# Attention normalisation moved from VectorE to ScalarE and GpSimd, weight rounding to GpSimd, and two prefetched weight buffers made one

### Which function is being tuned?

```python
# x, ctx: [32, 128, 512]; 8 heads of 16 features; softmax over 512 keys
x = x + attention(layernorm(x), ctx, ctx)
# softmax(q k / 4) @ v per head, q, k, v = [d, m] slices of 16 rows
# then, over 4096 tokens of 512 features, with 2 experts (w_fc [2,2048,512], w_proj [2,512,2048]):
logits = layernorm(x) @ w_router.T
h = layernorm(x) @ w_fc[e].T
y = square(where(h >= 0, h, 0.5 * h)) @ w_proj[e].T
x = x + y[top expert] * softmax(logits)[top expert]
```

### What does the change do?

ScalarE now copies the turned attention outputs (272 of 512 columns) to `o_raw`; GpSimd raises the row sums to the power -1 (16 columns) and multiplies. The turned outputs go to `a_bank` instead of `v_bank`, after steps 0 and 4 instead of 0 and 6. The rounding of both weight blocks moves from ScalarE to GpSimd, ahead of GpSimd's subtraction. Bank indices now run on across iterations. `w_buf1` is allocated in the second stage, so the first chunk of down weights loads there instead of in iterations 20 to 27.

```diff
-        V_ORDER = [... range(NCH + (s in (0, 2, 4, 6)))]
-        A_ORDER = [... range(GH + (s in (1, 3, 5, 6)))]
+        V_ORDER = [... range(NCH + (s in (2, 4)))]
+        A_ORDER = [... range(GH + (s in (0, 1, 3, 4, 5, 6)))]
...
             def split_weights(it, w):
-                pool.wait_ge(w_rounded[w], it + 1)
+                pool.wait_ge(a_read, a_through(it, 2 * w + 1, MORE))
                 wait(pool, w_stored[w], 16 * it)
+                pool.tensor_copy(w_parts[w][:, HI, :, :], w_raw[w][:, :, :]).then_inc(w_rounded[w], 1)
+                pool.wait_ge(w_rounded[w], it + 1)
                 pool.tensor_tensor(w_parts[w][:, LO, :, :], ..., ALU.subtract).then_inc(w_split[w], 1)
+            def normalise(it, s, b, g):
+                pool.wait_ge(a_read, a_through(it, s, MORE))
+                pool.tensor_tensor(rsum[:, g, :, :], o_raw[:, g, :, :, DH],
+                                   minus[:, :].unsqueeze(2).to_broadcast([P, NCH, GH]), ALU.pow).then_inc(rsum_done[g], 1)
+                pool.wait_ge(rsum_done[g], b + 1)
+                if g == 0 and b > 0:
+                    pool.wait_ge(v_filled, v_through(b, 2, MORE))
+                pool.tensor_tensor(o_norm[...], o_raw[:, g, :, :, 0:DH], rsum[...], ALU.mult).then_inc(norm_done[g], 1)
...
             def step(it, r):          # GpSimd
                 if has(it):
                     values(it, it, 1, r)
+                if has(it - 1):
+                    normalise(it, 0, it - 1, 1)
                 if has(b):
                     power(rstd1[:, :], mv1[:, 1:2], ve1, mv1_done, ve1_done, rstd1_done, b)
                     # then bias1, which ScalarE's layer norm (qf, step 1) waits for
...
+                if has(it):
+                    normalise(it, 4, it, 0)
                 if has(it + 1):
                     values(it, it + 1, 0, (r + 1) % RING)
...
             def step(it, r):          # ScalarE
                     exps(it, s)
+                    if s == 0 and has(it - 1):
+                        take_turned(it, s, it - 1, 1)
+                    if s == 4 and has(it):
+                        take_turned(it, s, it, 0)
...
-                    if (s == 2 or s == 5) and has(it):
-                        round_weights(it, {2: 1, 5: 3}[s])
+            def take_turned(it, s, b, g):
+                sc.wait_ge(a_filled, a_through(it, s, MORE))
+                wait(sc, norm_done[g], b)
+                nc.scalar.activation(o_raw[:, g, :, :, :], <a_bank, columns 0:DH + 1 of each head>,
+                                     ACT.Copy).then_inc(a_read, 1)
...
-            def norm(it, s, b, g):    # VectorE
-                nc.vector.reciprocal(rsum[:, :, :], got[:, :, :, DH]).then_inc(rsum_done[g], 1)
-                nc.vector.tensor_tensor(o_norm[...], got[:, :, :, 0:DH], rsum[...], ALU.mult).then_inc(v_read, 1)
...
+            for e in range(NE):       # SyncE, start of the second stage, after its first rows
+                load_down_chunk(0, e)
             for e in range(NE):
                 load_up_chunk(1, e)
```

More of the change, by code:

```diff
@@ L102, in build_program @@
         single_base = keep("single_base", [1, 1], I32)
-        w_buf = [keep("w_buf0", [P, NE * NCH * 2 * KC * P], F32R), keep("w_buf1", [P, NE * NCH * 2 * KC * P], F32R)]
+        w_buf = [keep("w_buf0", [P, NE * NCH * 2 * KC * P], F32R)]
         inner = ExitStack()
@@ L125, in build_program @@
         o_norm = sb("o_norm", [P, NCH, D], F32)
-        rsum = sb("rsum", [P, NCH, GH], F32)
+        o_raw = sb("o_raw", [P, NG, NCH, GH, DH + 1], F32)
+        rsum = sb("rsum", [P, NG, NCH, GH], F32)
+        minus = sb("minus", [P, 1], F32)
         row = sb("row", [P, RING, ROW], F32)
@@ L162, in sb2 @@
             return second.enter_context(nc.sbuf_tensor(name, shape, dt))
-        w_buf.append(sb2("w_buf2", [P, NE * NCH * 2 * KC * P], F32R))
+        w_buf += [sb2("w_buf1", [P, NE * NCH * 2 * KC * P], F32R), sb2("w_buf2", [P, NE * NCH * 2 * KC * P], F32R)]
         rows_in = sb2("rows_in", [P, SINGLES + 2 * PER, ROW], F32)
@@ L216, in build_program @@
         o_moved = [sem("o_moved0"), sem("o_moved1")]
+        o_turned = [sem("o_turned0"), sem("o_turned1")]
         rsum_done = [sem("rsum_done0"), sem("rsum_done1")]
+        norm_done = [sem("norm_done0"), sem("norm_done1")]
         stats2_done, mv2_done, ve2_done, rstd2_done = (
@@ L270, in build_program @@
         MORE = NCH
-        V_ORDER = [(s, j) for s in range(NQ) for j in range(NCH + (s in (0, 2, 4, 6)))]
-        A_ORDER = [(s, j) for s in range(NQ) for j in range(GH + (s in (1, 3, 5, 6)))]
+        V_ORDER = [(s, j) for s in range(NQ) for j in range(NCH + (s in (2, 4)))]
+        A_ORDER = [(s, j) for s in range(NQ) for j in range(GH + (s in (0, 1, 3, 4, 5, 6)))]
         def quad(it, s):
@@ L278, in v_exists @@
         def v_exists(it, s, j):
-            return has(score_unit(it, s, j)[0]) if j < MORE else has(it + {0: -1, 2: -1, 4: 1, 6: 0}[s])
+            return has(score_unit(it, s, j)[0]) if j < MORE else has(it + {2: -1, 4: 1}[s])
         def a_exists(it, s, j):
-            return has(quad(it, s)[0]) if j < MORE else has(it + {1: 0, 3: 0, 5: 3, 6: -1}[s])
+            return has(quad(it, s)[0]) if j < MORE else has(it + {0: -1, 1: 0, 3: 0, 4: 0, 5: 3, 6: -1}[s])
         def filled(order, exists, it, place):
@@ L302, in v_slot @@
             n = V_ORDER.index((s, j))
-            return v_bank[n % len(v_bank)], filled(V_ORDER, v_exists, it, n - len(v_bank) + 1)
+            return v_bank[(it * len(V_ORDER) + n) % len(v_bank)], filled(V_ORDER, v_exists, it, n - len(v_bank) + 1)
         def a_slot(it, s, j):
             n = A_ORDER.index((s, j))
-            return a_bank[n % len(a_bank)], filled(A_ORDER, a_exists, it, n - len(a_bank) + 1)
+            return a_bank[(it * len(A_ORDER) + n) % len(a_bank)], filled(A_ORDER, a_exists, it, n - len(a_bank) + 1)
         def flip_of_quad(n):
@@ L372, in chunk_ready @@
             n = item % 3
-            eng.wait_ge(chunk_loaded[n], 16 * ((PIECES if n < 2 else NE) + item // 3 * NE))
+            eng.wait_ge(chunk_loaded[n], 16 * ((PIECES if n == 0 else NE) + item // 3 * NE))
         def members(q):
@@ L454, in step @@
                     store_weights(it, 1)
-                if EARLY <= it < EARLY + 2 * PIECES:
+                if EARLY <= it < EARLY + PIECES:
                     n = it - EARLY
[L458 to L465, removed]
+                    sp.wait_ge(w_stored[0], 16 * it)
+                    e, k = n // NCH, n % NCH
+                    sp.dma_start(up_chunk(w_buf[0])[:, e, k, :, :, :].rearrange("p w k n -> p (w k n)").bitcast(F32),
+                                 up_t[e, k]).then_inc(chunk_loaded[0], 16)
             def load_up_chunk(c, e):
@@ L565, in _ @@
             pool.memset(neghalf[:, :], -0.5).then_inc(const_ready, 1)
+            pool.memset(minus[:, :], -1.0).then_inc(const_ready, 1)
             pool.wait_ge(const_a, 2)
@@ L573, in _ @@
             pool.iota(starts_i[:, :], pattern=[[P, NT]], base=0, channel_multiplier=0).then_inc(const_ready, 1)
-            pool.wait_ge(const_ready, 6)
+            pool.wait_ge(const_ready, 7)
             def power(dst, var, tmp, have, mid, done, b):
@@ L591, in split_weights @@
             def split_weights(it, w):
+                pool.wait_ge(a_read, a_through(it, 2 * w + 1, MORE))
+                wait(pool, w_stored[w], 16 * it)
+                pool.tensor_copy(w_parts[w][:, HI, :, :], w_raw[w][:, :, :]).then_inc(w_rounded[w], 1)
                 pool.wait_ge(w_rounded[w], it + 1)
-                wait(pool, w_stored[w], 16 * it)
                 pool.tensor_tensor(w_parts[w][:, LO, :, :], w_raw[w][:, :, :], w_parts[w][:, HI, :, :].bitcast(F32),
                                    ALU.subtract).then_inc(w_split[w], 1)
+            def normalise(it, s, b, g):
[5 more added lines that the diff above has]
+                    pool.wait_ge(v_filled, v_through(b, 2, MORE))
+                pool.tensor_tensor(
+                    o_norm[:, :, g * GH * DH:(g + 1) * GH * DH].rearrange("p j (h r) -> p j h r", h=GH),
+                    o_raw[:, g, :, :, 0:DH], rsum[:, g, :, :].unsqueeze(3).to_broadcast([P, NCH, GH, DH]),
+                    ALU.mult).then_inc(norm_done[g], 1)
             def place(it, b, slot_r):
@@ L740, in take_weights @@
                                      ACT.Copy).then_inc(a_read, 1)
[L742 to L747, removed]
+            def take_turned(it, s, b, g):
+                sc.wait_ge(a_filled, a_through(it, s, MORE))
+                wait(sc, norm_done[g], b)
+                nc.scalar.activation(
+                    o_raw[:, g, :, :, :],
+                    a_slot(it, s, MORE)[0][:, :].rearrange("p (j h r) -> p j h r", j=NCH, h=GH)[:, :, :, 0:DH + 1],
+                    ACT.Copy).then_inc(a_read, 1)
             def o_evac(b, g):
@@ L752, in o_evac @@
                 if not isinstance(b, int) or b > 0:
```

(28 more changed lines are left out.)

### Where does the old version spend its time?

One profiled execution on the slowest core, in us unless ns is written; L12 is line 12 of the kernel. 1 busy time (PEld: TensorE's weight loads), 2 busy tenths in 40 slices (PEclk: granted clock), 3 DMA queues, 4 the chain that ended last, 5 costly groups with the idle time before them and its releaser, 6 DMA issues. The chain is left out here.

```text
span 1668.5 us, 25126 instructions
## 1 busy us (share of the span) xinstructions
PE 1546.0 (93%) x8340; PEld 934.3 (56%) x8340; DVE 1019.2 (61%) x1885; ACT 960.1 (58%) x1815; POOL 409.0 (25%) x751
## 2 busy tenths in 40 slices
PE   4999999999999999999967999999999999999997
PEld 2433333333333333333326877888888888888885
DVE  6899999999999999999823233333332323333322
ACT  1688888888888888888752233333333333333332
POOL 4244444444444444445230001010000101010100
PEclk9999999999999999999998999999999999999999
DMA  4445545456565565564326757676676676666640
GB/s 146 136 136 186 166 162 181 154 180 199 161 213 181 171 211 174 193 209 155 118 82 233 292 203 278 206 213 211 181 236 188 205 213 207 209 212 182 212 139 26
DMA packets 156942, 306.92 MB, mean 184 GB/s; under 512 B 12240, under 2 KB 49104, under 8 KB 156048
## 3 DMA queue, kind: packets, MB, share of 16 engines
q1 hardware_dynamic: 151536, 288.21, 54.0%
q0 software_dynamic: 5280, 17.11, 2.6%
HBM read 202.18 MB, written 50.92 MB: 152 GB/s over the span
## 5 line engine op out<-in xcount | busy, mean ns | idle before, releaser
L1085 DVE TENSOR_REDUCE maxes<-v_bank 128x1 f32<-128x512 f32 x1024 | 646.9, 679 | 55.3 <-PE v_bank L847 52.9
L687 ACT ACTIVATE probs<-a_bank 128x512 f32<-128x512 f32 x1024 | 549.7, 611 | 124.3 <-PE a_bank L860 123.0
L847 PE MATMUL v_bank<-kst,qst 64*128 64x512 f32 x1024 | 406.7, 478 | 17.6 <-DMA qst<-pad_row 14.1
L860 PE MATMUL a_bank<-qst,kst 64*128 64x512 f32 x1024 | 397.4, 464 | 9.6 <-ACT probs L687 9.3
L860 PEld LDWEIGHTS a_bank<-qst,kst 64*128 64x128 f32 x1024 | 169.8, 185 | 311.5 <-ACT probs L687 236.8
L874 PE MATMUL o_bank<-probs,vt 128*32 128x512 f32 x2048 | 273.6, 605 | 51.3 <-ACT o_sb L754 50.8
L782 ACT ACTIVATE half_h<-v_bank 128x512 f32<-128x512 f32 x132 | 78.9, 598 | 382.1 <-PE v_bank L1002 334.2
L1244 DVE TENSOR_TENSOR leaky<-v_bank,half_h 128x512 f32<-128x512 f32 x132 | 91.3, 692 | 337.2 <-ACT half_h L782 337.1
L1018 PE MATMUL a_bank<-w_buf,act_t 128*128 128x512 f32 x864 | 223.6, 397 | 0.0
L667 POOL DMA_INDIRECT out<-rows_in x33 | 34.7, 1051 | 751.2 <-DVE rows_in L1268 746.1
L1002 PE MATMUL v_bank<-f_even,w_buf 128*128 128x512 f32 x768 | 189.4, 396 | 0.0
(11 more groups left out here) (117 smaller groups left out, 1481.2 us busy)
## 6 DMA issues: line engine op xcount, KB each, us to landing
w_buf<-up_t SPq DMA_DIRECT2D x120, 512.0 KB, 4.3
w_buf<-down_t SPq DMA_DIRECT2D x120, 512.0 KB, 4.4
kst<-kparts SPq DMA_DIRECT2D x96, 256.0 KB, 5.0
qst<-qparts SPq DMA_DIRECT2D x96, 256.0 KB
up_t<-w_parts SPq DMA_DIRECT2D x32, 512.0 KB, 2.9
down_t<-w_parts SPq DMA_DIRECT2D x32, 512.0 KB, 4.5
w_buf<-up_t SPq DMA_DIRECT2D x6, 2048.0 KB, 11.5
w_buf<-down_t SPq DMA_DIRECT2D x6, 2048.0 KB, 10.4
```

Of the source, the lines that this page charges most:

```text
L687: nc.scalar.activation(probs[:, q % 4, j, :], a_slot(it, s, j)[0][:, :], ACT.Exp, scale=SCALE).then_inc(a_read, 1)
L847: nc.tensor.matmul(bank[:, :], qst[top:top + HALF, slot, hp, c * P:(c + 1) * P], kst[top:top + HALF, slot, hp, :], start=True, stop=True). ...
L860: nc.tensor.matmul(bank[:, :], kst[top:top + HALF, slot, hp, c * P:(c + 1) * P], qst[top:top + HALF, slot, hp, :], start=True, stop=True). ...
L1085: nc.vector.reduce_max(maxes[:, score_slot(r, s), n:n + 1], v_slot(it, s, j)[0][:, :], AX.X).then_inc(v_read, 1)
```

### How long did it take before?

| what | value |
|---|---|
| profiled execution's own time | 1670.23 us |
| its span in the profile | 1668.5 us |
| PE busy over the span | 1546.0 us (93%) |
| DVE, ACT, POOL busy over the span | 61%, 58%, 25% |
| one period of the first stage (300.0 to 325.4 us): PE busy | 23.45 us |
| the same: DVE, ACT, POOL busy | 23.86, 21.72, 11.58 us |
| DVE reciprocal of 16 columns, mean | 248 ns |
| DVE product of 256 columns, mean | 424 ns |
| POOL subtraction of 512 columns (w_parts), mean | 1281 ns |
| POOL copy of 256 columns (vt), mean | 647 ns |

### What happened to the run time?

Change in run time: +5.1%.

The changed kernel takes 1753.58 us (median of four runs, 1750.64 to 1758.99), against 1670.41 us for the kernel before: 1.0506 times as long, 95% interval [1.0479, 1.0533], or 83 us more.

A forecast was written before the change was run, and what follows sets the result against it. In the first stage TensorE is busy 23.45 of 25.4 us, otherwise mostly waiting for ScalarE's output copy. GpSimd's delay, less the gain, nets 0.8 us over 32 periods, 25 us: 1695 us, range 1652 to 1800.

The forecast's parts named there:

- the side: Whole kernel: slower given 0.56, faster by over 0.2% 0.36, within 0.2% 0.08.
- the 16-column power costs 2 to 3 us: GpSimd's normalisation in the first stage: estimated cost of raising 16 columns of row sums to a power.
- bounds of 0.6 and 6.4 us: GpSimd's 16-column power: 0.6 us if the one-column price is fixed, 6.4 us if each column pays it.
- the layer norm then comes 1 to 2 us late and TensorE stops: ScalarE's layer norm, each period: it waits 1 to 2 us for GpSimd's bias, empties no banks, and TensorE stops.
- The chain of power and bias behind it and the product: GpSimd around the normalisation: power and bias for the layer norm take 1.4 us after it, the product 0.8 us.
- the net of this is 0.8 us a period: First stage: net loss of 0.8 us in each of 32 periods, 25 us in all.
- 0.2 to 0.3 us of credit: First stage: gain per period from the change without GpSimd's delay, 6 to 10 us in all.
- a rounding less on ScalarE: ScalarE between layer norm and output copy: one 0.65 us rounding gone, copy and TensorE could come 0.5 us earlier.
- the two turned tiles in the ring of three: ScalarE's three-bank ring: two extra tiles give back 0.2 to 0.3 us of the gain.
- VectorE's relief: VectorE, first stage: 0.25 + 0.42 us less work, twice a period, buys little because it ends few TensorE waits.
- the later load of the down weights: Second stage: the load has five up tiles to hide behind.

### Why was the prediction wrong: the side and the late bias were right, the size was not?

**The main cause.** GpSimd's 16-column power (2.92 us) and product (0.62 us) stood in its order ahead of the bias of the next layer norm. ScalarE waited 1.80 us for that bias in every period, and TensorE stopped behind it. With only the order turned round, bias first, the changed kernel took 1690.72 us instead of 1753.58, so this order accounts for 63 of the 83 us lost. With an idle 16-column power alone added to the old kernel, and nothing else changed, it took 1702.27 us instead of 1668.81. The traces give the shares of the longer span, 85.7 us. Over 28 periods the late bias costs 28 x 1.91 = 53 us, the difference between periods of 27.81 and, with the bias first, 25.90 us. Eight periods with a halved clock cost 8 x 1.41 = 11 us, and what remains without a late bias 28 x 0.45 = 13 us. The last batches, from the last layer norm to the end of the stage, cost 6.4 us, of which 3.0 were the power's (with a product in its place they cost 3.4), and start and second stage 2.

**That the 16-column power costs 2 to 3 us: right.** One column takes 0.58 us and sixteen 2.92, so each further column cost (2.92 - 0.58) / 15 = 0.16 us, on a fixed part of 0.42. The row of one column, from which the prediction had bounds of 0.6 and 6.4 us, could not tell this from 0.39 us a column. That the estimate came out was luck in part: no row stood behind 2 to 3 us.

**That the layer norm then comes 1 to 2 us late and TensorE stops: right.** It was 1.80 us, and 1.66 us of TensorE. The chain of power and bias behind it and the product, put at 1.4 and 0.8 us, were 1.26 and 0.62.

**That the net of this is 0.8 us a period: wrong, and this is the step that failed.** The measured net is 2.36 us at full clock. Three terms were mis-sized. First, and the largest: with 0.2 to 0.3 us of credit taken off, 0.8 us leaves about 1.05 for a lateness of 1 to 2 us, so part of it was taken to be absorbed, without a reason. It was not. A wait of 1.80 us made the period 1.91 us longer, and with the power alone added to the old kernel a wait of 1.06 us made it 1.17 us longer. That ScalarE's three banks hold less than the four score tiles of one step, and so give no store to live on, fits this; no run tried a late bias with a deeper ring. Second, a rounding less on ScalarE was to bring its copy of the output bank, and TensorE with it, 0.5 us earlier. With the roundings alone moved in the old kernel, the period fell by 0.10 us and TensorE's wait for that copy was the same 38.5 us over 600. ScalarE's unbroken run of work looked like the limit, but its tiles come from TensorE in the same steps: the copy came 0.07 us earlier behind the layer norm, and ScalarE waited 0.30 us for a score tile instead. Third, the two turned tiles in the ring of three were priced at 0.2 to 0.3 us. They cost 0.20 us at step 0 and 0.35 at step 4 of the eight steps of a period, by the spacing from one product to the next; less 0.10 for the roundings that is the 0.45 us. With a fourth bank in that ring the growth at step 0 went away. For step 4, where the turned tile now stands beside another in VectorE's ring, the split between the ring and TensorE's own work is open.

**What the prediction did not name: the clock.** TensorE's granted clock fell from 1.00 to 0.50, from 2.4 to 1.2 GHz, in 8 of 28 periods, 1.4 us each. Each period has a stop of 1.6 to 1.7 us behind the late bias. Each fall came behind such a stop, once 1.0 and seven times 1.8 us after its end, with TensorE at work again. In the kernel before, with the bias first and with the power alone added to the old kernel, no stop of the steady periods was over 1.09 us and no period was slow. By the Trainium skill, "TensorE: Matmul & The Clock Gate", Part 1: The HAM clock gate, the array's clock is gated to half when the engine has been idle and comes back once it is busy. The trace agrees with both levels; in it a stop of 1.7 us in an otherwise busy stream went before each fall, and 20 like it had none.

**That VectorE's relief buys little, and that the later load of the down weights is hidden: right.** VectorE's busy time in a period fell from 23.9 to 23.3 us, and step 6, which lost its turned tile in VectorE's ring, stayed 3.09 us long with the bias first. The second stage took 799.5 us instead of 798.4.

### What carries over to other kernels?

Ask of an instruction moved to an idle engine not only whether that engine has room, but what stands behind it in that engine's order and who waits for that: here GpSimd was busy 19.3 us of a period of 27.8 and still cost 63 us by the place of two instructions. In a pipeline tied by short rings of banks, count a delay on any path through the ring in full. Count the relief of an engine at nothing until the rows show that it did not itself wait for the others: here TensorE waited for ScalarE's copy, but moving two roundings of 0.65 us out of ScalarE's way gave 0.10 us. An operation's cost on one column says little of its cost on sixteen.

### What was not expected of the hardware?

A power on GpSimd costs 0.16 us for each further column of 128 x 1 values, as worked out above; a product of 16 columns in the same place took 0.215 us in all. The exponent makes no difference that shows: 16 columns to the power -0.5 took 2.95 us in the old kernel, to the power -1 2.92 in the changed one. The subtraction of 512 columns took 1271 ns, 2.5 ns a column with its fixed part, so the power is some sixty times dearer a column. By the Trainium skill, "GPSIMD Engine Reference", 3.1 Elementwise — side-by-side cycle accounting, an operation of two inputs takes about 2.6 cycles an element, which at the 1.2 GHz of its worked example is an estimated 2.2 ns. The trace agrees for the subtraction; the power's 0.16 us a column is far from it.

The rounding copy of 512 columns took GpSimd 639 ns on the mean (0.61 to 0.68 us in the changed kernel), no longer than ScalarE's 653 in the kernel before.

The clock of TensorE fell after only some of the equal stops: with the same stop of 1.7 us in each period, ordinary and slow ones follow each other as three and one for most of the stage. What picks the period was not tried.
